# Quantised ViT block: the absolute maxima of q, k and v taken over 8-token slices of all 64 images, two turns behind the transposes

## The chip, the core and the metric

The kernel runs on one core of a Trainium2 chip. Its engines are TensorE (PE; its weight loads are shown as PEld), VectorE (DVE), ScalarE (ACT), GpSimd (POOL) and SyncE (SP, which only issues transfers). The metric is the device time of one execution in microseconds (us); lower is better.

## The reference, cut to what matters

A vision transformer block: 64 images of 3 x 224 x 224 become 196 patch tokens and a class token each (197 tokens of 192 channels), then one attention block whose operands are quantised to 8 bits, then a mixture of experts. What the change touches is the quantisation of q, k and v, whose scale is the maximum over the whole tensor:

```python
def fake_quant(x, n_bits=8):
    qmax = 2 ** (n_bits - 1) - 1
    scale = jnp.maximum(jnp.max(jnp.abs(x)) / qmax, 1e-08)
    q = jnp.clip(jnp.round(x / scale), -qmax - 1, qmax) * scale
    return x + jax.lax.stop_gradient(q - x)
qkv = jnp.einsum('bnc,oc->bno', fake_quant(x), fake_quant(w_qkv)) + b_qkv
q, k, v = (qkv[0], qkv[1], qkv[2])          # after a reshape
attn = jnp.einsum('bhnd,bhmd->bhnm', fake_quant(q), fake_quant(k)) * scale
```

No score can be formed before the maxima of q, k and v over all 64 x 197 tokens are known, so the kernel computes all of q, k and v once for the maxima alone (stage `normalise`) and again, image pair by image pair, in the attention stage behind it.

## The kernel before, in words

The program is a row of stages; each of the five engines runs its own list of instructions in the written order, and semaphores tie the lists together. Stage `embed` (patches to tokens) ends at about 283 us, stage `normalise` (L521 to L780) follows, and at about 402 us the first attention stage begins, which needs the scales that `normalise` computes last.

In `normalise` the normalised tokens are made in 49 **turns** (`TURNS`), each of 4 tokens of all 64 images:

- ACT, `scalar` (L586): two scaled copies to `y` (L599), and two turns later the copies of the transposed turn out of PSUM into `x0` (channels 0 to 127, L591) and, for the turns that are not VectorE's, into `x1` (channels 128 to 191, L593).
- POOL, `gpsimd` (L607): rounds the turn (L611, L613) and once in seven turns writes the rows of ones under `x1` (L617).
- PE, `turn(t)` (L635): four transposes (L645, L646) into `pa[t % 2]` and, for the last channels, into `bank` (even t) or the fifth bank of `pq` (odd t). `turn(t)` waits for the rounding of t and for the copies of turn t - 2.
- DVE, `odd_turn(t)` (L730): from turn 7 on, VectorE makes the `x1` copy of the odd turns (`on_vector`, L557), the **cast** L732. There are 21, of the turns 7, 9, ..., 47.

`x0` and `x1` hold [channel, image, token]. On them stand the **products for the maxima**, `channels(g, d)` (L649): the 576 columns of the weights are five chunks j (four of 128, one of 64), a unit is one chunk of 16 images by the 28 tokens of a group g (two patch rows; 29 in the first with the class token) and takes two matmuls, one over `x0` and one over `x1`. Two units are a **double**: 4 matmuls into two of the four banks `pq[:, 0:4]`, which VectorE reduces in one instruction to two columns of absolute maxima (`maxima`, L734, L738). Doubles use the two halves of these banks in turn: double d waits until the reduction of d - 2 is done (`q_max`). A group has 10 doubles, 70 in all.

The order is written out by hand and is the same on PE and on DVE, step by step:

```python
for g in range(NG):                              # PE, L670
    for w2 in range(SIDE // 2):
        t = g * (SIDE // 2) + w2
        if t + 1 < NG * SIDE // 2:
            turn(t + 1)
        if g:
            for d in range(CUTS[w2], CUTS[w2 + 1]):
                channels(g - 1, d)
```

At step t PE transposes turn t + 1 and then forms the doubles of the step; DVE casts turn t if it is odd and from 7 on, and then reduces the same doubles (L741). `CUTS` deals the 10 doubles of group g - 1 out over the seven steps of group g as 1, 1, 2, 1, 2, 1, 2; the 10 of the last group follow behind the last turn. Then DVE reduces `mx` (L752) and, with PE, turns the columns into the three scales (L754 to L779).

Of the kernel before, what the change touches and what calls it, by code (L numbers as in the profile page):

```python
# [19 lines left out]
F32 = mybir.dt.float32  # L20
# [4 lines left out]
ALU = mybir.AluOpType  # L25
# [12 lines left out]
PB = 16  # L38
# [482 lines left out]
def normalise(p):  # L521
# [1 line left out]
    nc, I = p.nc, p.ins  # L523
    NT = NG * SIDE
    with ExitStack() as c:
        PAIRS = B // PB
# [8 lines left out]
        mx = p.sb("qkv_max", [128, NG, 5, PAIRS], F32, c)  # L535
        pa = [p.ps(f"pa{k}", [128, 4, 128], F32, c) for k in range(2)]
        pq = p.ps("pq", [128, 5, 512], F32, c)
        (chain, red, w_t, w_ok, b_in, b_mv, y_ready, half_ready, r_ready, t_done, x0_act, x1_act, x1_dve, cls_t,
         q_done, q_max, red2, max_ok, rows_ok, ones_ok) = p.sems(
            p.early, "b", "chain red w_t w_ok b_in b_mv y_ready half_ready r_ready t_done x0_act x1_act x1_dve cls_t "  # L540
            "q_done q_max red2 max_ok rows_ok ones_ok")
        DOUBLES = ([((q, j), (q, j + 1)) for q in range(PAIRS) for j in (0, 2)]
                   + [((q, 4), (q + 1, 4)) for q in range(0, PAIRS, 2)])
        ND = len(DOUBLES)
        CUTS = [ND * w // (SIDE // 2) for w in range(SIDE // 2 + 1)]

        def chunk(j):
            return min(128, 3 * D - j * 128)
# [5 lines left out]
        TURNS = NG * SIDE // 2  # L554
        FROM = SIDE // 2

        def on_vector(t):  # L557
# [62 lines left out]
        def tensor(pe):  # L620
                pe.wait_ge(p.peak_ok, 1)
                turn_maxima(nc, p, bank, pm[:, 0:1], 1, red)
                pe.wait_ge(max_ok, 1)
                spread_maxima(nc, p, bank, 1, red)
                pw = pq[:].bitcast(BF16)
                for t in range(5):
                    rows = 128 if t < 4 else 64
                    nc.tensor.transpose(pw[:, 0, t * 128:t * 128 + rows], wq[0:rows, t, 0:128], p.idb[0:rows, 0:rows])
                    nc.tensor.transpose(pw[0:D1, 1, t * 128:t * 128 + rows], wq[0:rows, t, 128:D], p.idb[0:rows, 0:rows])
                for t in range(2):  # L630
                    rows = 128 if t < 1 else 64
                    nc.tensor.transpose(pw[:, 2, t * 128:t * 128 + rows], wq[0:rows, 5 + t, 0:128], p.idb[0:rows, 0:rows])
                    nc.tensor.transpose(pw[0:D1, 3, t * 128:t * 128 + rows], wq[0:rows, 5 + t, 128:D], p.idb[0:rows, 0:rows])

                def turn(t):  # L635
                    b = t % 2
                    pe.wait_ge(r_ready, t + 1)
                    need(pe, x0_act, t - 1)
                    if t >= 2:
                        if on_vector(t - 2):  # L640
                            pe.wait_ge(x1_dve, vector_turns(t - 1))
                        else:
                            pe.wait_ge(x1_act, t - 1 - vector_turns(t - 1))
                    for u in range(2):
                        nc.tensor.transpose(first_channels(t)[:, u], yr[:, b, u, 0:128], p.idf[0:ROWS, 0:ROWS])  # L645
                        done = nc.tensor.transpose(last_channels(t)[:, u], yr[:, b, u, 128:D], p.idf[0:ROWS, 0:ROWS])  # L646
                    done.then_inc(t_done, 1)

                def channels(g, d):  # L649
                    if d == 0:  # L650
                        turns = (SIDE // 2) * (g + 1)
                        pe.wait_ge(x0_act, turns)
                        pe.wait_ge(x1_act, turns - vector_turns(turns))
                        need(pe, x1_dve, vector_turns(turns))
                        pe.wait_ge(ones_ok, g + 1)
                    need(pe, q_max, ND * g + d - 1)
                    first, n = columns(g)
                    for k, (q, j) in enumerate(DOUBLES[d]):
                        m = slice(j * 128, j * 128 + chunk(j))
                        o = pq[0:chunk(j), 2 * (d % 2) + k, 0:PB * n].rearrange("p (b x) -> p b x", b=PB)  # L660
                        images = slice(PB * q, PB * (q + 1))
# [8 lines left out]
                for g in range(NG):  # L670
                    for w2 in range(SIDE // 2):
                        t = g * (SIDE // 2) + w2
                        if t + 1 < NG * SIDE // 2:
                            turn(t + 1)
                        if g == 1 and w2 == 0:
# [12 lines left out]
        def vector(dve):  # L688
# [45 lines left out]
                def maxima(g, d):  # L734
                    dve.wait_ge(q_done, ND * g + d + 1)
                    (q, j), _ = DOUBLES[d]
                    to = mx[0:chunk(j), g, j:j + 2, q] if j < 4 else mx[0:chunk(j), g, j, q:q + 2]
                    dve.tensor_reduce(to, pq[0:chunk(j), 2 * (d % 2):2 * (d % 2) + 2, 0:PB * columns(g)[1]],  # L738
                                      op=ALU.max, axis=AXL.X, apply_absolute_value=True).then_inc(q_max, 1)

                for g in range(NG):  # L741
                    for w2 in range(SIDE // 2):
                        t = g * (SIDE // 2) + w2
                        if on_vector(t):
                            odd_turn(t)
                        if g:
                            for d in range(CUTS[w2], CUTS[w2 + 1]):
                                maxima(g - 1, d)
                for d in range(ND):
                    maxima(NG - 1, d)  # L750
                dve.wait_ge(q_max, ND * NG)
                link(dve.tensor_reduce(cst[:, 0:5], mx[:].rearrange("p g j q -> p j g q"), op=ALU.max, axis=AXL.XY))  # L752
# [1837 lines left out]
```

## Time and profile before

| | |
|---|---|
| time, median of 3 runs | 2129.43 us (2124.44 to 2132.34) |
| the profiled execution: its time, its span | 2127.23 us, 2125.4 us |
| mean granted TensorE clock | 0.692 of full speed |
| busy share of the span | PE 73%, DVE 67%, ACT 64%, POOL 51% |
| stage `normalise`, first PE product for the maxima to the last reduction | 301.9 to 394.5 us |
| products for the maxima (L662, L663) | 280 matmuls of 448 or 464 columns |
| their reductions (L738) | 70, 12 + 2 of them on 64 partitions |
| transposes of the turns (L645, L646) | 196 |

How to read it: busy shares are means over a span whose stages have different limits, so the argument has to be made inside `normalise`, in the order of time. A row of a timeline gives the start, the length, engine, line and tiles of an instruction, or of several merged ones (x3), and in brackets how long the engine was idle before it and who ended that. A matmul's length holds its passage through the array; what it costs in a row of matmuls is the distance from start to start.

### The profile page before, as it was taken

What the parts mean: (1) busy time and instruction counts of PE and PEld (TensorE: products, weight loads), DVE (VectorE), ACT (ScalarE), POOL (GpSimd) and SP (SyncE); (2) the same over time, 40 slices, a digit from 0 to 9 for tenths busy, and PEclk for the clock granted to TensorE, in tenths of its full rate; (3) what the DMA queues carried; (4) which work ended last, traced back from release to release, by engine and by line L of the source; (5) the groups of instructions that cost most, each with busy time, mean ns of one, the idle gap of its engine ahead of it and who ended that gap; (6) DMA issues with size and microseconds to landing.
All of it is one profiled execution on the core that took longest, in us unless ns stands there. A gap on an engine that the chain in (4) does not pass through costs nothing. (4 is left out here: it accounts for less than half of the span.)

```text
span 2125.4 us, 49630 instructions
## 1 busy us (share of the span) xinstructions
PE 1548.4 (73%) x12363; PEld 1024.4 (48%) x12364; DVE 1430.5 (67%) x3566; ACT 1362.2 (64%) x3779; POOL 1080.9 (51%) x1957
## 2 busy tenths in 40 slices
PE   6999989666565556637898667666628888888586
PEld 6999955211111111123444344333326676677586
DVE  3554568888888888955666666666665555555498
ACT  2333357299899999968999655555524454445586
POOL 2333346355445455524555436665646656656554
PEclk9999979755555555555555555555559888999799
DMA  7746200022222222225445353333334333434596
GB/s 294 279 188 256 83 26 1 25 86 81 73 85 80 73 80 87 86 68 135 143 145 150 115 154 121 120 120 120 105 100 111 107 100 104 112 105 126 166 335 212
DMA packets 128143, 263.34 MB, mean 124 GB/s; under 512 B 28308, under 2 KB 71587, under 8 KB 123496
## 3 DMA queue, kind: packets, MB, share of 16 engines
q1 hardware_dynamic: 99568, 202.16, 29.2%
q0 software_dynamic: 19840, 39.17, 5.3%
q10 hardware_dynamic: 8596, 20.52, 2.7%
q14 instruction: 97, 0.79, 0.1%
q8 instruction: 42, 0.69, 0.1%
HBM read 149.17 MB, written 108.01 MB: 121 GB/s over the span
## 5 line engine op out<-in xcount | busy, mean ns | idle before, releaser
L1045 ACT ACTIVATE exps_summed<-s,neg_shift 128x197 f32<-128x197 f32 x928 | 383.3, 444 | 39.7 <-POOL neg_shift L912 35.1
L2116 POOL DMA_INDIRECT expert_sums<-y_tile,row_places x216 | 221.7, 1026 | 149.6 <-ACT y_tile L2216 90.1
L1082 DVE TENSOR_REDUCE score_max<-s 128x788 f32 (+3 forms) x320 | 283.6, 889 | 14.7 <-PE s L982 7.8
L1450 ACT ACTIVATE exps<-st,scalars 128x788 f32<-128x788 f32 (+1 forms) x320 | 246.5, 898 | 16.3 <-PE st L1359 16.2
L401 PE MATMUL mm<-w_tok,x_transposed 128*128 128x192 f32 x1176 | 209.0, 328 | 1.0 <-ACT x_transposed L361 1.0
L1045 ACT ACTIVATION_READ_ACCUMULATOR exps_summed<-s,neg_shift (+1 forms) x928 | 207.3, 223 | 0.0
L401 PEld LDWEIGHTS mm<-w_tok,x_transposed 128*128 128x128 f32 x1176 | 190.5, 192 | 1.4 <-ACT x_transposed L361 1.4
L361 ACT COPY x_transposed<-tp 128x768 f32<-128x768 f32 x98 | 78.2, 799 | 176.0 <-PE tp L393 176.0
L1270 POOL TENSOR_SCALAR probs<-exps 128x788 bf16<-128x788 f32 (+1 forms) x160 | 130.3, 821 | 101.3 <-ACT exps L1450 101.2
L385 POOL TENSOR_SCALAR x_patches<-x_tile 128x768 f32<-128x768 f32 x98 | 81.8, 835 | 187.3 <-PE tp L393 171.5
L982 PE MATMUL s<-k_int,qk_int 16*128 16x197 bf16 x768 | 98.7, 354 | 103.5 <-ACT exps_summed L1045 85.5
L1665 POOL DMA_INDIRECT listed_rows<-z_rows_a,row_index x100 | 101.8, 1018 | 127.7 <-DVE row_index L1840 100.7
L1270 DVE TENSOR_SCALAR probs<-exps 128x788 bf16<-128x788 f32 (+1 forms) x160 | 94.2, 588 | 107.0 <-ACT exps L1450 74.2
L912 POOL TENSOR_TENSOR neg_shift<-score_max,neg_alpha 128x4 f32<-128x4 f32 (+1 forms) x320 | 64.4, 201 | 185.3 <-DVE score_max L1082 163.0
L2209 ACT ACTIVATE g<-dn,down_bias 128x256 f32<-128x256 f32 x216 | 92.6, 490 | 70.7 <-remote 43.2
L990 PE MATMUL s<-k_int,qk_int 16*64 16x197 bf16 x768 | 59.6, 368 | 97.4 <-ACT exps_summed L1045 97.1
L1067 DVE TENSOR_SCALAR qkv_y<-pqk,scalars 128x394 f32<-128x394 f32 (+1 forms) x192 | 116.5, 608 | 19.0 <-POOL v_slots L900 16.4
L2242 DVE TENSOR_TENSOR z_lo<-zt,z_hi 128x256 f16<-128x256 f32 x108 | 45.3, 419 | 113.4 <-ACT z_hi L2202 76.0
L2172 PE MATMUL up<-up_hi,g_hi 128*128 x432 | 113.2, 262 | 11.6 <-ACT y_tile L2216 6.3
L2172 PE MATMUL up<-up_lo,g_hi 128*128 x432 | 113.0, 262 | 8.3 <-issue 8.2
L982 PEld LDWEIGHTS s<-k_int,qk_int 16*128 16x128 bf16 x768 | 26.2, 106 | 190.1 <-ACT exps_summed L1045 133.9
L2172 PE MATMUL up<-up_hi,g_lo 128*128 x432 | 113.1, 262 | 5.6 <-issue 5.3
(418 smaller groups left out, 4629.8 us busy)
## 6 DMA issues: line engine op xcount, KB each, us to landing
x_tile<-in_x SPq DMA_DIRECT2D x21, 1792.0 KB, 10.9
z_tile<-listed_rows SPq DMA_DIRECT2D x108, 196.0 KB
v_ints<-v_slots SPq DMA_DIRECT2D x32, 480.0 KB, 2.6
v_slots_in<-v_ints SPq DMA_DIRECT2D x32, 480.0 KB, 3.7
q_ints<-qk_int SPq DMA_DIRECT2D x32, 295.5 KB, 2.6
k_ints<-k_int SPq DMA_DIRECT2D x32, 295.5 KB, 2.7
q_shifted<-q_ints SPq DMA_DIRECT2D x32, 295.5 KB, 3.6
k_ones<-k_ints SPq DMA_DIRECT2D x32, 295.5 KB, 4.3
```

The source lines that it names most:

```text
L385: pool.tensor_scalar(xs[:, w % 2, :].rearrange("p (f w) -> p f w", w=PATCH), src, 1.0, 0.0, ALU.mult, ALU.add).then_inc(xs_ready, 1)
L401: last = nc.tensor.matmul(mm[t % 2][:, 0:D], xt[:, t % 2, k * ROWS:(k + 1) * ROWS], w_tok[:, k, :], start=(k == 0), stop=(k == KCH - 1))
L982: ins = nc.tensor.matmul(o[:, 2 * b + m, 0:SEQ], qk[lo:lo + HD, s, g, m * SEQ:m * SEQ + 128], kk[lo:lo + HD, s, g, m * SEQ:(m + 1) * SEQ], ...
L1045: act.activation(gone[:, w % 2, k], ps[(turn + w) % 3][:, k, 0:SEQ], ACT.Exp, scale=alpha, bias=nb[:, s, to:to + 1], accum_out=p.lsum[:, b ...
L1067: dve.tensor_scalar(y[:, f % 2, 0:w], pqk[:, f % 2, 0:w], p.col(C_CQK if f < GRP else C_CV), p.col(C_MQ), ALU.mult, ALU.add).then_inc(y_re ...
L1082: dve.tensor_reduce(columns(m, u), src, op=ALU.max, axis=AXL.X).then_inc(max_done, 1)
L1270: eng.tensor_scalar(pr[:, s, at(u):at(u) + size(u), 0:SEQ], ex[:, v % 4, 0:size(u)], 1.0, 128.0, ALU.mult, ALU.add).then_inc(sem, 1)
L1450: act.activation(ex[:, v % 4, 0:size(u)], src, ACT.Exp, scale=alpha, bias=p.col(C_LNSA)).then_inc(e_ready, 1)
L1665: pool.indirect_dma_start(p.zs[:, :], bass.IndirectOffsetOnAxis(ap=idx[0:rows, s, 4 * a + t:4 * a + t + 1], axis=0), z[0:rows, s, t, :], N ...
L2116: pool.indirect_dma_start(p.yD[:, :], bass.IndirectOffsetOnAxis(ap=to[:, k, t:t + 1].bitcast(U32), axis=0), y[:, k, t, :], None, bounds_ch ...
L2172: last = nc.tensor.matmul(pu[b][:, t, 0:D], v[:, k % G, m, rows], w[:, cols], start=first, stop=(m == 1 and w is p.ul))
L2209: act.activation(g[:, k % 2, m], pd[k % 2][:, m], ACT.Gelu, scale=1.0 / WSCALE, bias=p.db[:, bass.ds(e * 2 + m, 1)]).then_inc(gs, 1)
```

## The change

The unit becomes one chunk of **8 tokens of all 64 images** (512 columns, an eighth `u`), so a unit needs two turns and not a whole group. There are 24 eighths, and a last slice of 4 tokens with the class token (257 columns, two matmuls more per chunk). 24 eighths have 60 doubles, the last slice two doubles and a single unit: 63. `doubles_at` deals them out: none before step 6, then at most 2 at an even step and 1 at an odd one, and a double no sooner than two steps behind the last turn that it reads. Every double now waits for its own turns (`x0_act`, `x1_act`, `x1_dve`, `ones_ok`), where only the first of a group did.

```diff
-        DOUBLES = ([((q, j), (q, j + 1)) for q in range(PAIRS) for j in (0, 2)]
-                   + [((q, 4), (q + 1, 4)) for q in range(0, PAIRS, 2)])
+        DOUBLES = []
+        for u in range(0, EIGHTS, 2):
+            DOUBLES += [((u, 0), (u, 1)), ((u, 2), (u, 3)), ((u + 1, 0), (u + 1, 1)), ((u + 1, 2), (u + 1, 3)),
+                        ((u, 4), (u + 1, 4))]
+        DOUBLES += [((EIGHTS, 0), (EIGHTS, 1)), ((EIGHTS, 2), (EIGHTS, 3)), ((EIGHTS, 4),)]
         ND = len(DOUBLES)
-        CUTS = [ND * w // (SIDE // 2) for w in range(SIDE // 2 + 1)]
+        def turns_of(d):
+            return min(2 * DOUBLES[d][-1][0] + 2, TURNS)
+        def doubles_at():
+            steps, d = [], 0
+            for t in range(TURNS):
+                n = 0 if t < 6 else 2 - t % 2
+                steps.append([])
+                while n and d < ND and turns_of(d) + 2 <= t:
+                    steps[t].append(d)
+                    d, n = d + 1, n - 1
+            return steps, list(range(d, ND))
+        STEPS, REST = doubles_at()
...
-                def channels(g, d):
-                    if d == 0:
-                        turns = (SIDE // 2) * (g + 1)
...
-                        pe.wait_ge(ones_ok, g + 1)
-                    need(pe, q_max, ND * g + d - 1)
+                def channels(d):
+                    turns = turns_of(d)
+                    pe.wait_ge(x0_act, turns)
+                    pe.wait_ge(x1_act, turns - vector_turns(turns))
+                    need(pe, x1_dve, vector_turns(turns))
+                    pe.wait_ge(ones_ok, (turns - 1) // FROM + 1)
+                    need(pe, q_max, d - 1)
...
-                        nc.tensor.matmul(o, cw0[:, m], x0[:, images, first:first + n], start=True, stop=False)
-                        last = nc.tensor.matmul(o, cw1[:, m], x1[:, images, first:first + n], start=False, stop=True)
+                        n = 8 if u < EIGHTS else 4
+                        parts = [(o[:, 0:B * n].rearrange("p (b x) -> p b x", b=B), slice(0, B), slice(1 + 8 * u, 1 + 8 * u + n))]
...
+                        for to, images, cols in parts:
+                            nc.tensor.matmul(to, cw0[:, m], x0[:, images, cols], start=True, stop=False)
+                            last = nc.tensor.matmul(to, cw1[:, m], x1[:, images, cols], start=False, stop=True)
                     last.then_inc(q_done, 1)
...
+                for t in range(TURNS):
+                    if t + 1 < TURNS:
+                        turn(t + 1)
+                    for d in STEPS[t]:
+                        if d == 0:
                             pe.wait_ge(w_ok, 1)
                             pe.wait_ge(b_mv, 48)
-                        if g:
-                            for d in range(CUTS[w2], CUTS[w2 + 1]):
-                                channels(g - 1, d)
-                for d in range(ND):
-                    channels(NG - 1, d)
+                        channels(d)
+                for d in REST:
+                    channels(d)
...
+                for t in range(TURNS):
+                    if on_vector(t):
+                        odd_turn(t)
+                    for d in STEPS[t]:
+                        maxima(d)
+                for d in REST:
+                    maxima(d)
```

`mx` shrinks from 140 to 125 columns, and the final reduction L752 reads those. The numbers of doubles that `doubles_at` gives to the steps, from step 6: 2, 1, 2, 1, 2, 1, 2, 1, 2, 1, 2, and from step 17 on 0, 2, 1, 2 over and over; 6 are left behind step 48 (three full ones and the last slice).

**VectorE, in the middle of the stage.** A cast is the `x1` copy of an odd turn; a reduction is one double. Before, groups of an even number g give 1 double to an odd step and 2 to the even one behind it, and groups of an odd number 2 and 1:

```order
L738 TENSOR_REDUCE qkv_max<-pq 128x2 [waits b_q_done] x3
L732 CAST xq_t<-pq 64x64x4 [waits b_t_done]
L738 TENSOR_REDUCE qkv_max<-pq 64x2 [waits b_q_done] x2
L738 TENSOR_REDUCE qkv_max<-pq 128x2 [waits b_q_done]
L732 CAST xq_t<-pq 64x64x4 [waits b_t_done]
L738 TENSOR_REDUCE qkv_max<-pq 128x2 [waits b_q_done] x3
L732 CAST xq_t<-pq 64x64x4 [waits b_t_done]
```

Now (the casts are those of turns 15, 17, 19 and 21; L748 is the old L732, L755 the old L738):

```order
L748 CAST xq_t<-pq 64x64x4 [waits b_t_done]
L755 TENSOR_REDUCE qkv_max<-pq 64x2 [waits b_q_done]
L755 TENSOR_REDUCE qkv_max<-pq 128x2 [waits b_q_done] x2
L748 CAST xq_t<-pq 64x64x4 [waits b_t_done]
L755 TENSOR_REDUCE qkv_max<-pq 128x2 [waits b_q_done] x2
L748 CAST xq_t<-pq 64x64x4 [waits b_t_done]
L755 TENSOR_REDUCE qkv_max<-pq 64x2 [waits b_q_done]
L755 TENSOR_REDUCE qkv_max<-pq 128x2 [waits b_q_done] x2
L748 CAST xq_t<-pq 64x64x4 [waits b_t_done]
```

Between two casts there were two to four reductions; there are now three and two by turns, and the last two before a cast always belong to the even step.

**TensorE, at one odd turn.** `b_x1_dve` counts the casts. Before (turn 15, then the first double of a group):

```order
L645 MATMUL pa<-ident_f,y_rounded 128x128 [waits b_x1_dve,b_x0_act,b_r_ready]
L646 MATMUL pq<-ident_f,y_rounded 64x128
L645 MATMUL pa<-ident_f,y_rounded 128x128
L646 MATMUL pq<-ident_f,y_rounded 64x128
L662 MATMUL pq<-xq_t,w_qkv 128x448 [waits b_ones_ok,b_x1_dve,b_q_max,b_x1_act,b_x0_act]
L663 MATMUL pq<-xq_t,w_qkv 128x448
```

Now (turn 18 with no double behind it, turn 19, and the first double of step 18; L662 and L663 are the old L645 and L646, L681 and L682 the old L662 and L663):

```order
L662 MATMUL pa<-ident_f,y_rounded 128x128 [waits b_x1_act,b_x0_act,b_r_ready]
L663 MATMUL maxima<-ident_f,y_rounded 64x128
L662 MATMUL pa<-ident_f,y_rounded 128x128
L663 MATMUL maxima<-ident_f,y_rounded 64x128
L662 MATMUL pa<-ident_f,y_rounded 128x128 [waits b_x1_dve,b_x0_act,b_r_ready]
L663 MATMUL pq<-ident_f,y_rounded 64x128
L662 MATMUL pa<-ident_f,y_rounded 128x128
L663 MATMUL pq<-ident_f,y_rounded 64x128
L681 MATMUL pq<-xq_t,w_qkv 128x512 [waits b_ones_ok,b_x1_dve,b_q_max,b_x1_act,b_x0_act]
L682 MATMUL pq<-xq_t,w_qkv 128x512
```

The doubles of an even step stand behind the transposes of the next odd turn, as before; those transposes wait for the cast of the odd turn before.

## Rows read from the trace of the kernel before

**Rows 1.** The page: granted TensorE clock in 40 slices of 53 us, tenths of full speed.

```profile
PEclk9999979755555555555555555555559888999799
```

**Rows 2.** Busy time by stretch: length, then PE, PEld, DVE, ACT, POOL, PEclk, DMA share, GB/s.

```profile
285.00:301.00 16.00, 11.36 (x45) 6.39 (x44) 10.73 (x24) 13.61 (x34) 11.80 (x19) 0.50 0.01 1
...
319.69:372.19 52.50, 48.84 (x274) 26.42 (x272) 46.33 (x57) 41.14 (x100) 35.37 (x62) 1.00 0.00 1
...
1780.00:1784.00 4.00, 1.83 (x16) 1.18 (x15) 0.41 (x1) 0.20 (x1) 2.62 (x5) 1.00 0.44 132
```

**Rows 3.** Timeline of VectorE, 300 to 396: start us, us, then the instruction.

```profile
300.73 0.47 DVE L732 CAST xq_t<-pq 64x256 bf16<-64x256 f32 x1 [3.99 <-PE pq L646]
303.71 1.13 DVE L738 TENSOR_REDUCE qkv_max<-pq 128x2 f32<-128x928 f32 x1 [2.51 <-PE pq L663]
...
319.69 0.45 DVE L732 CAST xq_t<-pq 64x256 bf16<-64x256 f32 x1
320.04 1.06 DVE L738 TENSOR_REDUCE qkv_max<-pq 128x2 f32<-128x896 f32 x1
321.76 2.09 DVE L738 TENSOR_REDUCE qkv_max<-pq 128x2 f32<-128x896 f32 x2 [0.66 <-PE pq L663]
323.77 0.46 DVE L732 CAST xq_t<-pq 64x256 bf16<-64x256 f32 x1
...
338.65 0.45 DVE L732 CAST xq_t<-pq 64x256 bf16<-64x256 f32 x1
...
342.15 0.46 DVE L732 CAST xq_t<-pq 64x256 bf16<-64x256 f32 x1
...
380.36 14.09 DVE L738 TENSOR_REDUCE qkv_max<-pq 128x2 f32<-128x896 f32 x13
394.48 0.30 DVE L752 TENSOR_REDUCE class_stats<-qkv_max 128x5 f32<-128x140 f32 x1
```

**Rows 4.** Timeline of TensorE over the same cast: one odd turn and its first double.

```profile
320.29 0.30 PE L645 MATMUL pa<-ident_f,y_rounded 128*128 128x128 f32 x1 [0.39 <-DVE xq_t L732]
...
320.64 0.27 PE L646 MATMUL pq<-ident_f,y_rounded 128*64 128x128 f32 x1
320.75 0.36 PE L662 MATMUL pq<-xq_t,w_qkv 128*128 128x448 bf16 x1
320.95 0.36 PE L663 MATMUL pq<-xq_t,w_qkv 67*128 67x448 bf16 x1
...
321.36 0.36 PE L663 MATMUL pq<-xq_t,w_qkv 67*128 67x448 bf16 x1
```

**Rows 5.** Waits of VectorE, 301 to 394: us in total, times, longest us.

```profile
DVE qkv_max L738 <- PE pq L663: 12.5, 16, 2.5
```

**Rows 6.** VectorE's reductions by shape, whole run: busy us, mean ns.

```profile
L1082 DVE TENSOR_REDUCE score_max<-s 128x788 f32 x192 | 186.2, 972 | 9.7 <-PE s L982 4.5 <-PE s L990 4.1
...
L738 DVE TENSOR_REDUCE qkv_max<-pq 128x2 f32<-128x896 f32 x48 | 51.0, 1080 | 6.1 <-PE pq L663 5.6
...
L1082 DVE TENSOR_REDUCE score_max<-s 128x394 f32 x48 | 26.8, 558 | 0.0
```

**Rows 7.** Timeline of TensorE in the experts stage: matmuls over contiguous columns.

```profile
1705.70 0.27 PE L2157 MATMUL dn<-z_hi,down_hi_hi 128*128 128x256 f16 x1
1705.81 0.27 PE L2158 MATMUL dn<-z_hi,down_lo_zero 128*128 128x256 f16 x1
```

**Rows 8.** Timeline of TensorE, turn 7 to the first doubles, and the clock's rise.

```profile
300.19 0.42 PE L646 MATMUL pq<-ident_f,y_rounded 128*64 128x128 f32 x1
...
301.71 0.42 PE L646 MATMUL maxima<-ident_f,y_rounded 128*64 128x128 f32 x1
301.92 0.59 PE L662 MATMUL pq<-xq_t,w_qkv 128*128 128x464 bf16 x1
...
303.09 0.59 PE L663 MATMUL pq<-xq_t,w_qkv 67*128 67x464 bf16 x1
...
309.52 0.37 PE L662 MATMUL pq<-xq_t,w_qkv 128*128 128x464 bf16 x1
```

More of the change, by code:

```diff
@@ L525, in normalise @@
     with ExitStack() as c:
-        PAIRS = B // PB
+        TURNS = NG * SIDE // 2
+        EIGHTS = TURNS // 2
         rstd, t0, cst, wq, brow, pm, bank = p.row_rstd, p.row_peak, p.cst, p.wq, p.qkv_b, p.pm, p.bank
@@ L534, in normalise @@
         cq = p.sb("class_q", [128, D], BF16, c)
-        mx = p.sb("qkv_max", [128, NG, 5, PAIRS], F32, c)
+        mx = p.sb("qkv_max", [128, EIGHTS + 1, 5], F32, c)
         pa = [p.ps(f"pa{k}", [128, 4, 128], F32, c) for k in range(2)]
@@ L553, in normalise @@
         cw1 = p.cw1
-        TURNS = NG * SIDE // 2
         FROM = SIDE // 2
@@ L647, in turn @@
                     done.then_inc(t_done, 1)
-                def channels(g, d):
-                    if d == 0:
-                        turns = (SIDE // 2) * (g + 1)
-                        pe.wait_ge(x0_act, turns)
-                        pe.wait_ge(x1_act, turns - vector_turns(turns))
-                        need(pe, x1_dve, vector_turns(turns))
-                        pe.wait_ge(ones_ok, g + 1)
-                    need(pe, q_max, ND * g + d - 1)
-                    first, n = columns(g)
-                    for k, (q, j) in enumerate(DOUBLES[d]):
-                        m = slice(j * 128, j * 128 + chunk(j))
-                        o = pq[0:chunk(j), 2 * (d % 2) + k, 0:PB * n].rearrange("p (b x) -> p b x", b=PB)
-                        images = slice(PB * q, PB * (q + 1))
-                        nc.tensor.matmul(o, cw0[:, m], x0[:, images, first:first + n], start=True, stop=False)
-                        last = nc.tensor.matmul(o, cw1[:, m], x1[:, images, first:first + n], start=False, stop=True)
+                def channels(d):
[5 more added lines that the diff above has]
+                    need(pe, q_max, d - 1)
+                    for k, (u, j) in enumerate(DOUBLES[d]):
+                        m = slice(j * 128, j * 128 + chunk(j))
+                        o = pq[0:chunk(j), 2 * (d % 2) + k, :]
+                        n = 8 if u < EIGHTS else 4
+                        parts = [(o[:, 0:B * n].rearrange("p (b x) -> p b x", b=B), slice(0, B), slice(1 + 8 * u, 1 + 8 * u + n))]
+                        if u == EIGHTS:
+                            parts.append((o[:, B * n:B * n + 1].rearrange("p (b x) -> p b x", b=1), slice(0, 1), slice(0, 1)))
+                        for to, images, cols in parts:
+                            nc.tensor.matmul(to, cw0[:, m], x0[:, images, cols], start=True, stop=False)
+                            last = nc.tensor.matmul(to, cw1[:, m], x1[:, images, cols], start=False, stop=True)
                     last.then_inc(q_done, 1)
@@ L732, in odd_turn, with maxima @@
                     dve.tensor_copy(turned_to(x1, D1, t), by_image(last_channels(t))).then_inc(x1_dve, 1)
[L734 to L738, printed above, removed]
-                                      op=ALU.max, axis=AXL.X, apply_absolute_value=True).then_inc(q_max, 1)
[L741 to L752, printed above, removed]
+                def maxima(d):
+                    dve.wait_ge(q_done, d + 1)
+                    (u, j), n = DOUBLES[d][0], len(DOUBLES[d])
+                    to = mx[0:chunk(j), u, j:j + n] if j < 4 else mx[0:chunk(j), u:u + n, j]
+                    width = 8 * B if u < EIGHTS else 4 * B + 1
+                    dve.tensor_reduce(to, pq[0:chunk(j), 2 * (d % 2):2 * (d % 2) + n, 0:width],
+                                      op=ALU.max, axis=AXL.X, apply_absolute_value=True).then_inc(q_max, 1)
+                for t in range(TURNS):
[5 more added lines that the diff above has]
+                    maxima(d)
+                dve.wait_ge(q_max, ND)
+                link(dve.tensor_reduce(cst[:, 0:5], mx[:].rearrange("p u j -> p j u"), op=ALU.max, axis=AXL.X))
                 link(dve.tensor_copy(pm[:, 0:1], cst[:, 0:1]))
```

6 lines of the change are left out of this document (removed).

## The prediction, made before the changed kernel had run

> **What bounds the kernel now.** I read the granted clock by slices first, then the busy times by stretch, then the timelines of VectorE and TensorE inside the stage `normalise`. The page's clock [rows 1] says that the stage stands in the sixth to eighth slice and that the slices behind it are at 5 tenths: whatever the stage leaves of the clock, the attention stage runs at 1.2 GHz, so a shift of the stage's end moves the rest as it is. Nothing can run beside it, since the attention stage needs the three scales, and those need the last reduction. So the whole question is when the last reduction ends. Before, that is 380.36 + 14.09 = 394.45 us, and the reduction of the maxima themselves follows at 394.48 [rows 3].
>
> By stretch [rows 2] VectorE is the fullest engine of the steady part: 46.33 of 52.50 us, with ACT at 41.14 and POOL at 35.37. TensorE shows 48.84, but its lengths overlap. VectorE is not full, though: it waits 12.5 us, 16 times, for a product [rows 5]. The timeline shows which wait that is. The cast of an odd turn starts at 319.69, the one reduction of the odd step at 320.04, and the first of the even step only at 321.76, after 0.66 us of idling; the next cast starts at 323.77 [rows 3]. TensorE shows why [rows 4]: its transposes of the next odd turn start at 320.29, released by that very cast, the first product at 320.75, the fourth at 321.36. The doubles of the even step stand behind these transposes. So there is a **loop from cast to cast**: cast, transposes, first double, two reductions, cast. Its time is 0.60 (cast start to transposes) + 0.46 (to the first product) + 0.61 (to the fourth) + 0.40 (to the reduction) + 2.01 (two reductions, 321.76 to 323.77) = 4.08 us for two turns. Where the odd step has two doubles and the even one has one, the wait is covered: 338.65 to 342.15, 3.50 us [rows 3]. Before, the two patterns alternate by group.
>
> **The change part by part.**
>
> *The order.* From turn 9 on every even step has two doubles, every odd step one or none. So every pair of turns gets the long loop, and the cover by a second double in the odd step is gone. One double in the odd step (0.35 + 1.2 us behind the cast) ends before the first product of the even step can be reduced, and none ends earlier still: both kinds of pair take the same time.
>
> *The width.* A reduction of 896 elements takes 1.080 us; two shapes of another one, 394 and 788 elements, give (972 - 558) / 394 = 1.05 ns per element [rows 6]. So 1024 elements: 1.080 + 128 x 1.05 ns = 1.214 us, 514 elements 0.684, 257 elements 0.425. All reductions: 60 x 1.214 + 2 x 0.684 + 0.425 = 74.6 us, against 70 x 1.08 = 75.6: no gain there.
>
> *The product.* 448 columns cost (321.36 - 320.75) / 3 = 0.203 us from start to start [rows 4]; at 2.4 GHz the columns alone are 0.187. A matmul over 256 contiguous columns costs 0.11, which is 3 ns over its columns [rows 7]. The other 13.6 ns I put on the 16 separate runs of 28 tokens that one product reads, 0.85 ns each. The new product reads 64 runs of 8 tokens: 213 + 3 + 64 x 0.85 = 0.27 us. No row shows runs this short, so this is an estimate. The low end is no price per run, 0.216; the far end is the pitch of the lower clock, 512 / 1.2 = 0.427, which a rival below prices. I take 0.27, since the row with the 13.6 ns reads the same tensor. The Trainium skill (TensorE: Matmul & The Clock Gate, section Back-to-back issue gap) gives N / 2.4 + 2.5 ns for a single warm matmul, 0.216 here; by the same rule 448 columns are 0.189, and the trace has 0.203. With 0.216 the sum would be 4.2 us smaller. The skill also says (Advanced Engine Details and Errata, section SBUF Cachelines) that two hits on a 16-byte line are needed to hide the memory's latency and that an access to another line each time is penalised, which speaks against runs of 16 bytes; spread over such lines the 13.6 ns would make the product an estimated 0.24 us and the sum 2.3 us smaller.
>
> *The new loop.* Against 4.08: three distances and the last product each 0.067 longer, 0.27; two reductions each 0.134 longer, 0.27. That is 4.62 us. The second double of the step (1.08 us of products) is ready before the first reduction (1.21 us) ends, so it adds nothing. The four more waits of each double were there for the first double of every group; I cost them at nothing, as they are long fulfilled by the time.
>
> *The start.* Doubles begin at step 6, behind turn 7, whose last transpose starts at 300.19 [rows 8]; the distance 301.71 to 301.92 puts the first product at 300.40, against 301.92. TensorE is then at 1.2 GHz: a product is 512 / 1.2 = 0.427 (before 0.39). From the fourth product to the reduction are 0.62 us (303.09 to 303.71), now 0.66. So the reductions of double 0 start at 302.34 and of double 1 at 304.05, and the **cast of turn 7, which stands behind both, moves from 300.73 to 305.2** [rows 3]. Turn 8 and double 2 fill TensorE until 306.4, turn 9 until 307.2, double 3 until 308.9; its reduction starts at 309.2, that of double 4 at 310.4, and the cast of turn 9 at 311.5. The clock rose at 309.5 before, some 7.6 us after the first product [rows 8]; now I expect it 1.5 us earlier or at the same place, which moves this by about 1 us either way.
>
> *The end.* Casts of the turns 9 to 47: 19 loops of 4.62 = 87.8, so the last cast starts at 399.3. Behind it no turn holds anything up: 0.35 + 6 x 1.214 + 2 x 0.684 + 0.425 = 9.4 us. The 13 reductions in a row of before (14.09 us) become 9, a gain of some 5 us that the loops have used up. Last reduction at 408.7.
>
> **Sum:** 408.7 - 394.45 = +14.3 us. On the profiled execution's 2127.23 us that is 2141.5; the median of the runs shown lies 2.2 us above that execution, so on the median it is 2143.7, **2144 us**. Bounds: 0.216 for the product gives +10; a clock that rises late and a somewhat dearer run give +20. Its own range: 2137 to 2152.
>
> **Rivals.**
>
> *A: the order doesn't hold VectorE up* (not slower than before). The mechanism: the first double of each even step is ready when VectorE gets there, because TensorE is far enough ahead. Then VectorE is the bound from 302.34: 74.6 + 21 x 0.35 for the casts + 2.8 us of waiting while the clock is low = 84.8, end at 387.1, -7.4 us: 2122 us, which is still within 0.5% of before. It decides if the wait behind a cast falls below 0.35 + 1.21 us where the odd step has a double, and to nearly nothing where it has none. For it: the doubles begin earlier and the tail is shorter. Against it: the 0.66 us [rows 3] come back in every pair of the pattern 1, 2, and half of the new pairs have no double at all to cover them. Chance 0.18.
>
> *B: the clock falls back.* The new loops leave TensorE more idle, and the stretch before the products, transposes alone with 11.36 of 16 us busy, was at 0.50 [rows 2]. At 1.2 GHz the loop is 0.60 + 0.85 + 1.28 + 0.66 + 1.71 (now the second double is late) + 1.13 = 6.2 us, 19 of them 31 us more, the tail 3 more: +48, 2177 us. Against it: once up, the clock stood at 1.00 with 1.83 of 4 us busy [rows 2], and the loops keep about 60 to 75%. Chance 0.07.
>
> That the change isn't made as described is excluded by the order of the instructions shown above.
>
> **How the numbers follow.** The forecast has the remaining 0.75. The range 2126 to 2154 holds nearly all of it and about half of rival A, some 0.83; the time at the lower clock is left out. One can tell changes of about 0.5% here, 10.6 us. Slower by more than that (over 2140) are B and seven eighths of the forecast, 0.72; within 0.5% are the forecast's low end and most of A, 0.25; faster by more, 0.03, needs A and cheaper reductions as well.
>
> **What would show it.** Right: casts 4.6 us apart over the whole of 312 to 399, with a wait of VectorE for the product behind every one of them, 0.7 to 0.9 us where a reduction stands between and about 2 us where none does; its waits for products add up to about 30 us instead of 12.5; the first cast at about 305; nine reductions in a row at the end; clock 1.00 throughout. Products 0.27 apart, or 0.22 if runs cost nothing. Wrong: casts 3.4 to 3.5 us apart and VectorE full (A), products 0.43 apart in the middle of the stage (B), or a last reduction before 394 us.

## The result and the profile after

The changed kernel takes 2142.1 us (median of 10 runs, 2138.7 to 2146.8) against 2127.4 us (10 runs, 2122.5 to 2132.3): a ratio of 1.0069 with a 95% interval of 1.0056 to 1.0081, so 14.7 us slower. Its profiled execution took 2139.02 us with a span of 2137.2 us.

VectorE's timeline of the changed kernel; L748 is the cast and L755 the reduction, and behind the tiles stand the shapes and the idle time ahead:

```profile
303.11 1.23 DVE L755 TENSOR_REDUCE qkv_max<-pq 128x2 f32<-128x1024 f32 x1 [5.72 <-PE pq L682]
304.60 1.23 DVE L755 TENSOR_REDUCE qkv_max<-pq 128x2 f32<-128x1024 f32 x1 [0.26 <-PE pq L682]
305.74 0.47 DVE L748 CAST xq_t<-pq 64x256 bf16<-64x256 f32 x1
...
310.47 0.45 DVE L748 CAST xq_t<-pq 64x256 bf16<-64x256 f32 x1
...
333.88 0.46 DVE L748 CAST xq_t<-pq 64x256 bf16<-64x256 f32 x1
334.37 1.22 DVE L755 TENSOR_REDUCE qkv_max<-pq 64x2 f32<-64x1024 f32 x1
336.24 2.35 DVE L755 TENSOR_REDUCE qkv_max<-pq 128x2 f32<-128x1024 f32 x2 [0.66 <-PE pq L682]
338.51 0.45 DVE L748 CAST xq_t<-pq 64x256 bf16<-64x256 f32 x1
340.88 2.36 DVE L755 TENSOR_REDUCE qkv_max<-pq 128x2 f32<-128x1024 f32 x2 [1.91 <-PE pq L682]
343.15 0.46 DVE L748 CAST xq_t<-pq 64x256 bf16<-64x256 f32 x1
...
347.80 0.46 DVE L748 CAST xq_t<-pq 64x256 bf16<-64x256 f32 x1
351.08 1.23 DVE L755 TENSOR_REDUCE qkv_max<-pq 128x2 f32<-128x1024 f32 x1 [2.83 <-PE pq L682]
352.56 1.23 DVE L755 TENSOR_REDUCE qkv_max<-pq 128x2 f32<-128x1024 f32 x1 [0.25 <-PE pq L682]
353.70 0.46 DVE L748 CAST xq_t<-pq 64x256 bf16<-64x256 f32 x1
...
400.11 0.45 DVE L748 CAST xq_t<-pq 64x256 bf16<-64x256 f32 x1
400.60 2.43 DVE L755 TENSOR_REDUCE qkv_max<-pq 64x2 f32<-64x1024 f32 x2
403.26 2.44 DVE L755 TENSOR_REDUCE qkv_max<-pq 128x2 f32<-128x1024 f32 x2 [0.23 <-PE pq L682]
405.93 3.04 DVE L755 TENSOR_REDUCE qkv_max<-pq 128x2 f32<-128x1024 f32 x3 [0.23 <-PE pq L682]
409.44 1.02 DVE L755 TENSOR_REDUCE qkv_max<-pq 128x2 f32<-128x514 f32 x2 [0.47 <-PE pq L682]
```

Read from cast to cast: 333.88, 338.51, 343.15, 347.80. A pair of turns takes 4.63 to 4.65 us, with a reduction in the odd step (wait 0.66) or without one (wait 1.91). That holds for 17 of the 19 pairs from turn 9 on; one early pair took 4.84 us, and one, in which the clock fell, 5.90. Before it was mostly 4.08 or 3.50, by groups [rows 3]. The last reduction ends at 410.46, against 394.45. Its waits for products between 300 and 412 us (in total, times, longest) are the counterpart of [rows 5]:

```profile
DVE qkv_max L755 <- PE pq L682: 31.6, 26, 5.7
```

Busy times over these pairs (length, then PE, PEld, DVE, ACT, POOL, clock, DMA share, GB/s), the counterpart of [rows 2]; no engine is full, and PE's lengths overlap:

```profile
311.00:400.00 89.00, 76.32 (x347) 35.65 (x348) 64.75 (x67) 53.34 (x129) 45.25 (x78) 0.98 0.00 1
```

TensorE's timeline shows the first transpose of an odd turn, released by the cast, and then the first double; further down, the one place where the clock fell after its rise at the start:

```profile
339.11 0.30 PE L662 MATMUL pa<-ident_f,y_rounded 128*128 128x128 f32 x1 [1.36 <-DVE xq_t L748]
...
339.58 0.43 PE L681 MATMUL pq<-xq_t,w_qkv 128*128 128x512 bf16 x1
339.85 0.44 PE L682 MATMUL pq<-xq_t,w_qkv 67*128 67x512 bf16 x1
340.12 0.44 PE L681 MATMUL pq<-xq_t,w_qkv 128*128 128x512 bf16 x1
340.40 0.44 PE L682 MATMUL pq<-xq_t,w_qkv 67*128 67x512 bf16 x1
...
348.40 0.30 PE L662 MATMUL pa<-ident_f,y_rounded 128*128 128x128 f32 x1 [1.37 <-POOL y_rounded L630]
...
349.13 0.63 PE L681 MATMUL pq<-xq_t,w_qkv 128*128 128x512 bf16 x1
349.57 0.62 PE L682 MATMUL pq<-xq_t,w_qkv 67*128 67x512 bf16 x1
```

At 339.58 the products stand 0.275 us apart ((340.40 - 339.58) / 3); at 349.13 they stand 0.43 to 0.44 apart, the pitch of 1.2 GHz. That loop took 5.90 us.

At 348.40, as at most of the odd turns, the profile names GpSimd's rounding and not the cast as what ended the wait. GpSimd's timeline shows the two roundings that ended last before it:

```profile
345.14 0.51 POOL L630 TENSOR_SCALAR y_rounded<-y_rounded 128x384 f32<-128x384 f32 x1
347.79 0.51 POOL L630 TENSOR_SCALAR y_rounded<-y_rounded 128x384 f32<-128x384 f32 x1
```

Counted from turn 0, these are the roundings of the turns 27 and 28 (L630 is the old L613). The transposes at 348.40 are those of turn 27, whose rounding had ended at 345.65; the one named belongs to the next turn. From the start of the cast to these transposes it is 0.60 to 0.61 us in all 20 pairs from turn 7 on, whichever engine is named. So the cast is what they wait for.

### The profile page after: what moved, and what is told of

Read it like the earlier page. It is cut to its first block and busy times, and to the rows that moved or that the text cites. A ratio compares the mean times of both kernels' runs of the same rounds, so it can differ in the third digit from the quotient of the medians.

```text
span 2137.2 us, 49694 instructions
## 1 busy us (share of the span) xinstructions
PE 1557.4 (73%) x12343; PEld 1023.5 (48%) x12344; DVE 1431.5 (67%) x3559; ACT 1362.2 (64%) x3779; POOL 1082.4 (51%) x1957
## 5 line engine op out<-in xcount | busy, mean ns | idle before, releaser
L497 DVE TENSOR_TENSOR h_rows_all<-mm,posb 128x192 f32<-128x192 f32 x98 | 35.0, 358 | 119.6 <-PE mm L401 119.6
L1679 POOL DMA_INDIRECT listed_rows<-z_rows_b,row_index x100 | 99.7, 997 | 30.5 <-issue 30.5
```

Source lines behind the costliest of these rows:

```text
L1679: pool.indirect_dma_start(p.zs[:, :], bass.IndirectOffsetOnAxis(ap=idx[0:rows, s, 4 * a + t:4 * a + t + 1], axis=0), z[0:rows, s, t, :], N ...
```

## The experiments

All edits are to the changed kernel unless the kernel before is named. The ratio and its interval come from several rounds; a dash marks a single run. In the two rows with one run per product the products read the weights in place of the tokens, so the kernel leaves out the true maxima; these rows show where time goes and are no versions to use. Three more runs, on the length, the distance and the starts of the runs, were for the pitch of the products alone.

| run | us | before, same call | ratio (95%) | last reduction ends, us |
|---|---|---|---|---|
| odd step with two doubles | 2130.25 | 2126.57 | 1.0022 (1.0007 to 1.0037) | 396.96 |
| cast first | 2126.24 | 2126.57 | 1.0002 (0.9989 to 1.0014) | 393.72 |
| kernel before, cast first | 2119.34 | 2126.57 | 0.9976 (0.9957 to 0.9995) | 388.78 |
| no cast on VectorE | 2124.72 | 2126.57 | 0.9990 (0.9979 to 1.0001) | 393.41 |
| one run per product | 2139.17 | 2127.12 | - | 401.14 |
| the same, cast first | 2113.06 | 2127.12 | - | 382.87 |
| kernel before, no cast on VectorE | 2117.01 | 2127.12 | 0.9953 (0.9935 to 0.9970) | 388.47 |
| aligned tokens, cast first | 2118.30 | 2129.32 | 0.9947 (0.9928 to 0.9965) | 383.20 |
| aligned tokens, no cast on VectorE | 2118.60 | 2129.32 | 0.9940 (0.9922 to 0.9958) | 381.95 |

Ends and times don't match to the microsecond: what follows the last reduction took 1727 to 1736 us in these profiled executions, in no order that I could tie to the edits.

**Is it the loop?** *Two doubles in the odd step* and one in the even one, in place of one and two:

```diff
-                n = 0 if t < 6 else 2 - t % 2
+                n = 0 if t < 6 else 1 + t % 2
```

> The changed kernel with the steps' doubles the other way round: at most 1 at an even step, 2 at an odd one. Theory (loop cast, transposes, first double, the even step's reductions, next cast): pairs with 2 and 1 take 0.40 + 2 x 1.22 + 1.14 = 4.0 us without a wait, pairs with 1 and 1 take 2.36 + 1.14 = 3.5, in place of 4.64 for every pair; last reduction near 392 us, some 19 us earlier than in the changed kernel, about 2123 us. Rival (the width: 512 columns in short runs and 1024 elements a reduction are what costs, wherever they stand): casts stay 4.6 apart, no change from 2142 us.

Pairs with one and one took 3.51 us (casts at 325.94 and 329.46), as expected; pairs with two and one took 4.44, not 4.0, with a wait of 0.47 for the product. The end came at 396.96 and not near 392. That is 11 of the 14.7 us back by the order alone (2130.25 is 3.7 above its kernel before). What the loop doesn't explain of the 4.44 us came out in the next runs; TensorE has no gap in these pairs.

*The cast first*: VectorE casts turn t + 1 at the head of step t, ahead of the step's reductions, so that the transposes no longer wait behind them. Once in the changed kernel and once in the kernel before:

```diff
                 for t in range(TURNS):
-                    if on_vector(t):
-                        odd_turn(t)
+                    if on_vector(t + 1) and t + 1 < TURNS:
+                        odd_turn(t + 1)
```

> The changed kernel, but VectorE makes the cast of turn t + 1 at the head of step t, ahead of that step's reductions. Theory: the loop is broken, VectorE alone bounds: 303.1 + 74.6 of reductions + 21 x 0.4 of casts + about 3 us of waits at the start and the end = 389, 21 us earlier than the changed kernel's 410.5, about 2121 us; casts 3.4 to 3.5 us apart; nearly no waits of some 0.66 or 1.9 us. Rival (the width is the cause): 2142 us, as no product and no reduction changes.

> The kernel before with the same edit: the cast of turn t + 1 at the head of step t. Theory: the 0.66 us waits go (about 15 of them), last reduction near 390 in place of 394.5, about 2123 us against 2127 (ratio 0.998). Rival (the waits in the kernel before are TensorE's own shortage, not the cast's place): no change beyond 1 us, and the waits stay.

*No cast on VectorE*, ScalarE makes every copy to `x1`:

```diff
-            return t % 2 == 1 and t >= FROM
+            return False
```

> The changed kernel with every x1 copy on ScalarE, none on VectorE. Theory: no loop over VectorE is left, and VectorE loses 21 x 0.4 us as well; ScalarE needs 49 turns x 1.6 us = 78 from 286, VectorE 303.1 + 74.6 + 3 = 381: last reduction near 381, about 2113 us. Rival (the width is the cause): at most the 8 us of the casts, about 2134 us. Rival (ScalarE becomes the bound and the turns fall behind): later than 385 us, with VectorE waiting for products in the steady part.

Without the loop the end comes some 17 us sooner in both, so the loop is what cost the time. But both missed their figure by 5 to 12 us in the same way: four turns take 7.53 us. Busy times by stretch (length, then PE, PEld, DVE, ACT, POOL, clock, DMA share, GB/s) with the cast first:

```profile
325.28:385.00 59.72, 59.72 (x284) 28.95 (x282) 53.05 (x55) 42.43 (x104) 36.34 (x63) 1.00 0.00 1
```

TensorE has no gap: 59.72 of 59.72 us, and without a cast on VectorE 59.81 of 60.00 (325 to 385), where ScalarE is busy for 47.18. As its lengths overlap, the sum says more: four turns are 20 products of 0.275 and 16 transposes of 0.11, 7.3 of the 7.53 us. With the loop broken the 8-token products make TensorE the bound, not VectorE. In the kernel before, the cast first makes the pairs with three reductions 3.50 to 3.51 us in both patterns (3.61 to 3.70 in the first group and where two of the reductions stand on 64 partitions), its waits for products fall from 12.5 to 5.0 us, and the end is 388.78, as expected.

**What makes a product cost 0.275 us?** In the next two the products of the eighths read 512 contiguous columns of the weights, all else alike; in the second the cast comes first as well.

```diff
+                            if u < EIGHTS:
+                                f0, f1 = (v[:, 0:512].rearrange("p (b x) -> p b x", x=8) for v in (cw0, cw1))
...
```

> The changed kernel, but its 512-column products read 512 contiguous columns of the weights in place of 64 runs of 8 tokens (the maxima are then of other products; the short last slice stays). Theory: a product costs 0.216 us from start to start in place of 0.275, so the loop is 4 x 0.059 shorter, 4.40 us in place of 4.64; the waits of 1.9 and 0.67 us stay as 1.7 and 0.43; last reduction some 5 us earlier than the changed kernel's. Rival (run length costs nothing, 0.275 is the price of 512 columns): 0.275 and 4.64 stay.

> The cast at the head of the step before, and contiguous columns as in the run beside it. With the cast first alone four turns took 7.53 us and TensorE had no gap. Theory (the cost of short runs, on TensorE, is the next bound behind the loop): TensorE needs 20 x 0.216 + 16 x 0.108 + 0.3 = 6.4 us for four turns, VectorE 5 x 1.214 + 2 x 0.4 = 6.9, so VectorE bounds: 6.9 for four turns, last reduction near 388 in place of 393.7. Rival (something else holds TensorE, its waits or the pace of ScalarE and GpSimd): 7.5 stays.

The pitch fell to 0.218 and the loop to 4.41 us (casts at 325.38, 329.79, 334.20), so the reading and not the width is what exceeds the columns. From first to last reduction it took 100.5 us against 107.35. The loop stands all the same, and this one run is still 12 us above its kernel before. With both obstacles gone VectorE is busy for 49.99 of 52.00 us (325 to 377), TensorE by its overlapping lengths for 49.86, and four turns take about 6.8 us. The end, 382.87, came 5 us sooner than expected, in part because the whole stage began sooner in this execution.

Then the length of the runs, chosen by d % 5, again over columns of the weights:

```diff
...
+                                x, step = ((512, 512), (32, 33), (16, 17), (8, 9), (16, 18))[d % 5]
+                                f0, f1 = (v[:, 0:512 // x * step].rearrange("p (b x) -> p b x", x=step)[:, :, 0:x] for v in (cw0, cw1))
...
```

> The changed kernel with its 512-column products over the weights, read by turns as 512 contiguous columns, 16 runs of 32 (step 33), 32 runs of 16 (step 17), 64 runs of 8 (step 9) and 32 runs of 16 (step 18); the maxima are then of other products. Theory (a fixed price per run, 0.9 ns): 0.216, 0.231, 0.245, 0.274 and 0.245 us from start to start. Rival (the price is by 16-byte lines touched, 0.49 ns each): contiguous 0.247, 16 runs 0.255, 32 runs 0.261, 64 runs 0.275.

Measured: one run 0.217; 16 runs at step 33 0.227; 32 at step 17 0.233; 64 of 8 at step 9 0.243; 32 at step 18 0.217. No price per run: 32 runs at an even step cost nothing. And 64 runs of 8 stay 32 ns below the kernel's own 0.275. So the next two read `x0` and `x1` themselves, 504 columns, with the steps and first elements varied behind the last turn; the doubles of the steps from 44 on are left for that place:

```diff
...
+                            if d in REST and u < EIGHTS:
+                                x, step, k = ((504, 504, 1), (8, 9, 63), (8, 10, 63), (8, 40, 63), (8, 200, 63), (8, 198, 63),
+                                              (8, 197, 63), (28, 197, 18), (28, 198, 18))[(d - REST[0]) % 9]
...
```

> What makes a product over 64 runs of 8 tokens cost 31 ns more than one over 64 runs of 8 at a step of 9? The doubles that would stand in steps 44 to 48 are left for the row behind the last turn, and the full ones of that row read 504 columns each out of x0 and x1: one run; 63 runs of 8 at steps 9, 10, 40, 200, 198 and 197; 18 runs of 28 at steps 197 and 198. Their maxima are those of other columns, so this part of the computation is changed. 504 columns at 2.4 GHz are 0.210 us; one run should show 0.213. Theory alignment (only runs that start at an odd element cost something): steps 10, 40, 200 and 198 show 0.213, step 9 0.24, and step 197 the same 0.24, so that the kernel's 0.275 would have another cause, such as the writers of x0 and x1. Theory distance (runs that lie far apart cost by themselves): steps 200 and 198 show about 0.24, step 40 something between, step 197 0.27. Theory both at once (odd starts cost more when the runs lie far apart): steps 198 and 200 show 0.213, step 197 0.27, step 9 0.24. For the runs of 28, alignment and both at once expect 0.213 at step 198 and 0.22 to 0.23 at step 197, distance about the same for both.

```diff
...
+                                x, step, k, at = ((504, 504, 1, 0), (504, 504, 1, 0), (8, 200, 63, 4), (8, 200, 63, 1), (8, 200, 63, 2),
+                                                  (8, 200, 63, 5), (8, 42, 63, 0), (8, 42, 63, 1), (8, 196, 63, 0), (28, 200, 18, 0))[d - REST[0]]
...
```

> The same kernel with other steps and first elements behind the last turn (maxima of other columns again), since the run before left neither of its theories whole: at the clock of 2.4 GHz one run of 504 columns took 0.213 to 0.217 us, 63 runs of 8 at steps 10, 40 and 200 no more, at step 198 0.233, at step 197 0.267. Theory two parts: a run that touches one more stretch of 16 bytes than it needs, and shares it with no neighbour, costs 20 ns / 47 = 0.43 ns (at step 198 47 of the 63 runs do), and one that starts at an odd element 0.85 ns more (27 ns / 32 of the runs at step 9). It expects at step 200: start 4 and start 2 0.240, starts 1 and 5 0.29; at step 42: start 0 0.233, start 1 0.29; at step 196 (31 runs cross) 0.227; 28 tokens at step 200 0.213. Rival, only odd starts and changing distances to a 16-byte mark count: step 200 with start 4 and start 2 stays at 0.213, starts 1 and 5 give 0.267, steps 42 and 196 are as above. Second rival, only the distance between runs and oddness count: step 42 stays at 0.213 from start 0 and 0.24 to 0.267 from start 1, step 196 shows 0.233.

TensorE's timeline of the first of the two, the last two products at step 200, then all four at step 198 and at 197 (the pitch is from start to start):

```profile
402.46 0.38 PE L687 MATMUL pq<-xq_t,w_qkv 128*64 128x504 bf16 x1
402.67 0.38 PE L688 MATMUL pq<-xq_t,w_qkv 67*64 67x504 bf16 x1
403.33 0.39 PE L687 MATMUL pq<-xq_t,w_qkv 128*128 128x504 bf16 x1 [0.28 <-DVE qkv_max L761]
...
404.03 0.40 PE L688 MATMUL pq<-xq_t,w_qkv 67*128 67x504 bf16 x1
404.44 0.43 PE L687 MATMUL pq<-xq_t,w_qkv 128*128 128x504 bf16 x1
...
405.24 0.43 PE L688 MATMUL pq<-xq_t,w_qkv 67*128 67x504 bf16 x1
```

0.213 at step 200 (400 bytes), 0.233 at 198, 0.267 at 197; 0.213 at step 40. The first products of that place ran at 1.2 GHz, the run of step 9 among them (0.42), and tell nothing of the price. The 18 runs of 28 tokens took 0.227 at step 197 and at 198 alike. Distance alone has fallen (200 costs nothing), and so has the odd start alone (198 is even). The second run, mean of three pitches, with what the theory of two parts expected in brackets: step 200 from element 4 0.237 (0.240), from 2 0.240 (0.240), from 1 0.277 (0.29), from 5 0.267 (0.29); step 42 from 0 0.243 (0.233), from 1 0.287 (0.29); step 196 0.223 (0.227); 28 tokens at step 200 0.213 (0.213). Both rivals fall: from element 4 the step of 200 isn't free, and at step 42 near runs aren't either. For runs of 8 the two parts hold in kind: a run over a 16-byte mark costs about 0.4 ns and an odd start more. Their sizes stay open. An odd start cost 0.48 ns ((0.267 - 0.237) / 63 runs) in one case and 0.85 in another (step 9), and step 42 from element 0 came out 10 ns dearer than expected. Runs of 28 don't fit: at step 198 only 5 of the 18 touch one stretch of 16 bytes more than they need, which would make 0.215, and it took 0.227. There the start off a mark costs as much without odd starts as with them.

Of the kernel's 64 runs 56 cross a mark and 32 start at an odd element (394 bytes from image to image). By the sizes above that is an estimate of 56 x 0.43 + 32 x (0.48 to 0.85) = 39 to 51 of the 58 ns; the rest isn't accounted for.

**A version that is faster than both.** *The kernel before with no cast on VectorE*, the edit shown above:

> The kernel before (28 tokens of 16 images, 0.203 us a product) with every x1 copy on ScalarE. Theory: no loop over VectorE and long runs, so neither of the two bounds: turns at the pace of TensorE and ScalarE, about 1.65 us, then some 12 reductions in a row: last reduction near 384 in place of 394.5, 2117 us, below both kernels. Rival (ScalarE's 21 more copies slow the turns): no better than the kernel before with the cast first, 2119 to 2122 us.

It took 2117.01 us, as expected, but that is partly luck: the end came at 388.47 and not near 384, only 6.0 us ahead of the kernel before, while the times differ by 10.1. TensorE is full in its steady part:

```profile
320.00:372.00 52.00, 52.00 (x304) 29.16 (x301) 47.31 (x45) 48.48 (x125) 38.31 (x67) 1.00 0.00 1
```

*Aligned tokens*: an image takes 208 elements in place of 197, and its class token stands at element 7, so that each 8-token slice starts on a 16-byte mark. In the attention stage the two matmuls over a pair of images take the pair as two runs, and the values' products start at the new place. First with the cast first, then with no cast on VectorE:

```diff
+STEP, LEAD = 208, 7
...
-            p.x0 = far("xq_t0", [128, B, SEQ], BF16)
-            p.x1 = far("xq_t1", [KB, B, SEQ], BF16)
+            x0 = far("xq_t0", [128, B, STEP], BF16)
+            x1 = far("xq_t1", [KB, B, STEP], BF16)
+            p.x0, p.x1 = x0[:, :, LEAD:LEAD + SEQ], x1[:, :, LEAD:LEAD + SEQ]
...
```

> The cast a step earlier, as before, and the tokens of an image laid out so that every slice of 8 starts on a 16-byte mark: image step 208 elements in place of 197, 7 elements ahead of the class token. Everything is computed. If the 58 ns between 0.275 and 0.217 are the starts of the runs alone, the products stand 0.217 apart, TensorE is no longer full, and VectorE's own work sets the pace: four turns in about 6.7 us instead of 7.53, last reduction 10 us earlier than with the cast alone, some 2115 us. If the 58 ns belong to the kernel's tensors in another way (their writers, the distance between images), the pitch stays at 0.27 and the time at 2126. What the attention stage makes of pairs of images that no longer touch isn't known; its TensorE work is at 1.2 GHz, so I expect nothing.

> The same layout, and every copy to x1 on ScalarE, so that nothing of the turns stands in VectorE's list. TensorE needs 20 x 0.217 + 16 x 0.108 + 0.3 = 6.4 us for four turns, VectorE 5 x 1.19 = 6.0, ScalarE by its 48.48 of 52.00 us for 31 turns 6.3: all three are near their bound. If one of them alone sets the pace, four turns take 6.4 us, the last turn's copies come at about 370, the last reduction ends near 380 and the time is some 2112 us. If ScalarE's two copies a turn are held up by the transposes that wait for them, four turns take 7 us or more and the time is 2117 or above, no better than the kernel before with the same edit.

TensorE's timeline with the cast first, now over the tokens themselves, and then the busy times by stretch:

```profile
330.12 0.38 PE L682 MATMUL pq<-xq_t,w_qkv 128*128 128x512 bf16 x1
330.33 0.38 PE L683 MATMUL pq<-xq_t,w_qkv 67*128 67x512 bf16 x1
330.55 0.38 PE L682 MATMUL pq<-xq_t,w_qkv 128*128 128x512 bf16 x1
330.77 0.38 PE L683 MATMUL pq<-xq_t,w_qkv 67*128 67x512 bf16 x1
```

```profile
325.00:368.00 43.00, 41.78 (x231) 22.67 (x229) 41.15 (x45) 34.69 (x91) 32.30 (x56) 1.00 0.00 1
```

The pitch is 0.217: all of the 58 ns went with where the runs start. Four turns take about 6.8 us, and the end is 10.5 us earlier than with the cast first alone. The time, 2118.30 us, was expected at 2115. Taking the cast away altogether adds nothing more that the times can tell (2118.60, expected 2112): the end is 381.95, near the 380 expected, but four turns still take about 6.8 us where 6.4 was expected. TensorE is busy for 41.59 of 43.00 us there (325 to 368), ScalarE for 37.44 and VectorE for 37.21; what holds the pace isn't shown. These two and the kernel before without casts are each some 0.5% faster than the kernel before; their intervals don't tell them apart. So finer products pay only with the loop broken and the starts aligned, and then no more than one edit to the kernel before.

## Why the prediction was right, and where its steps missed

- *The loop from cast to cast* was the mechanism. Predicted 4.62 us for both kinds of pair, measured 4.63 to 4.65 in 17 of 19. The waits came out at 0.59 to 0.87, mostly 0.66, and at 1.91 us (predicted 0.7 to 0.9 and about 2). In all they are 31.6 us (about 30), but 5.7 of these are the one wait for the first product, ahead of the loops. Undoing either the order or the cast's place removed most or all of the loss. The four more waits of each double, put at nothing, stand in the runs with the cast first too, where TensorE has no gap.
- *The product*: 0.27 predicted, 0.275 measured. The size was right and its reason wrong: the step put 13.6 ns on 16 runs at a fixed price. Runs have no such price (32 at step 18 are free); they pay by where they start. Runs of 28 tokens themselves show it: 18 of them took 0.227 at step 197 and 0.213, the price of one run, at step 200. The Trainium skill (TensorE: Matmul & The Clock Gate, section Back-to-back issue gap) gives N / 2.4 + 2.5 ns for a single warm matmul, 0.216 for 512 columns, which the trace agrees with where the read is contiguous or aligned (0.217) and not in the kernel (0.275). For runs of 8 the mark that counted lies every 16 bytes. That is the size of the line that the Trainium skill states (Advanced Engine Details and Errata, section SBUF Cachelines); the prediction's estimate of 0.24 from it lacked the odd starts, and step 198, which has none, took 0.233 for 504 columns.
- *The reductions*: 1.214, 0.684 and 0.425 us predicted, 1.221, 0.684 and 0.408 measured.
- *The start*: first reductions at 302.34 and 304.05, cast of turn 7 at 305.2, cast of turn 9 at 311.5; measured 303.11, 304.60, 305.74 and 310.47. The stage itself was 0.7 us later in this execution (the last transpose of turn 7 at 300.87, against 300.19 [rows 8]). The step that missed is the clock's rise: expected at 308 to 309.5, which is 7.6 us or more behind the first product, it came at about 304.2, 3.1 us behind the one at 301.08. So from the cast of turn 7 to that of turn 9 it took 4.73 us and not 6.3.
- *Clock 1.00 throughout* failed in one place: mean 0.98 between 311 and 400, one loop of 5.90 us, 1.25 us lost. Rival B was right in kind for one loop of 19.
- *The tail*: nine reductions in a row, 9.4 us, were predicted; it took 10.35, as VectorE waited 0.23, 0.23 and 0.47 us for products there. Two full doubles took 2.67 us (403.26 to 405.93) and not 2 x 1.22: a double's products wait for its half of the banks, and then the reduction for the products.
- *The sum*: +14.3 us for the end, measured +16.0, of which 0.7 is the later stage; the times differ by 14.7. That this comes so close is partly luck. Against the forecast the start gave back 1.0 us, the 19 loops cost 1.8 more (1.25 of it the clock) and the tail 0.95 more. And the two profiled executions differ by only 11.8 us (2139.02 and 2127.23), as what follows the last reduction took 1726.7 us in one and 1731.0 in the other.
- *Rival A* priced the case without the loop at 2122 us with VectorE as the bound. With the loop broken it measured 2124.72 and 2126.24, with TensorE as the bound: its sum left out TensorE's own 7.3 us per four turns.

## What to carry to other kernels

Where two engines hand work back and forth in written order, follow one round of it from row to row: here such a loop set the pace while no engine was full (VectorE 64.75 of 89.00 us), and it was cheaper to break (a copy one step earlier, or on another engine) than to make the work finer. Before pricing what comes after a wait is gone, sum each engine's own rows for the same stretch, also for the one whose idle rows look harmless. Where the profile names what ended a wait, count the turns: the instruction named can belong to the next one. When an operand is cut into short runs, look at where the runs start, not at how many there are: a padded step gave back all that the cut had cost each product.

## What was not expected of the hardware

A product over 512 columns at 2.4 GHz took 0.217 us contiguous or with every run of 8 on a 16-byte mark, and 0.275 with 394 bytes from run to run; 32 runs of 32 bytes at 36 bytes took 0.217. The casts into the aligned tile took 0.40 us instead of 0.45 to 0.47. Once up, the clock fell a single time in the changed kernel's stage, after 1.37 us in which TensorE waited, and did not fall after waits of 1.37 and 1.36 us at 329.84 and 339.11. With contiguous products TensorE waited 1.59 us at every second odd turn, and the clock stayed at 1.00 from 302 to 388. In the run on the distance of the runs it fell at the same turn (from 348.16 on), in the run on their starts it did not; what told these apart no run shows.
